# Matmul groups cut to follow the weight casts piece by piece

**Profile.** One profiled execution on the slowest core, in us unless ns is written; L12 is line 12 of the kernel. 1 busy time (PEld: TensorE's weight loads), 2 busy tenths in 40 slices (PEclk: granted clock), 3 DMA queues, 4 the chain that ended last, 5 costly groups with the idle time before them and its releaser, 6 DMA issues.

```text
span 1366.0 us, 13873 instructions; the slowest of 8 cores (1356.1 to 1366.0 us)
## 1 busy us (share of the span) xinstructions
PE 966.8 (71%) x4000; PEld 394.9 (29%) x4000; DVE 533.7 (39%) x1209; ACT 434.2 (32%) x820; POOL 116.6 (9%) x136
## 2 busy tenths in 40 slices
PE   0314878777777787777778777778787777777875
PEld 0101333332333333223333332233333323333332
DVE  1123444433433444344334443433444434344442
ACT  1222333323323333223333333233333232333332
POOL 3100000000000000000000000000000000000000
PEclk9855787777778777777778777787877777787777
DMA  3761000000000000000000000000000000000000
GB/s 99 244 213 55 32 16 31 32 16 31 32 32 32 16 32 31 16 32 32 31 32 16 31 23 25 31 32 32 18 30 32 16 31 32 31 32 16 32 16 16
DMA packets 17295, 53.91 MB, mean 39 GB/s; under 512 B 3044, under 2 KB 3300, under 8 KB 17222
## 3 DMA queue, kind: packets, MB, share of 16 engines
q1 hardware_dynamic: 12032, 40.11, 8.5%
q10 hardware_dynamic: 3462, 6.63, 1.6%
q0 software_dynamic: 1728, 6.29, 1.3%
HBM read 36.12 MB, written 16.91 MB: 39 GB/s over the span
## 4 chain that ended last, share of the span: by engine, by line
PE 31%; DVE 22%; issue 16%; ACT 15%; DMA 12%; POOL 2%; DVEq 1%; ACTq 1%; POOLq 0%; SPq 0%
PE pv L591 8%; PE pq L674 5%; DVE wstf L689 4%; PE pal L745 4%; PE pk L674 4%; DMA selc<-pzs 3%; PE pw L745 3%; DMA pzs<-pzt 3%; ACT L766 3%; ACT bsc L766 2%; ACT xnt_h L467 2%; DVE bsc L680 2%; DVE ncsf L754 2%; DVE bsc L768 2%; DVE xnf L531 2%
## 5 line engine op out<-in xcount | busy, mean ns | idle before, releaser
L774 POOL TENSOR_TENSOR xb<-bsc,xb 128x1024 f32<-128x1024 f32 x32 | 76.3, 2384 | 763.8 <-DVE bsc L771 763.8
L745 PE MATMUL pal<-wo_h,yt_h 128*128 128x512 bf16 x256 | 119.3, 620 | 17.9 <-ACT yt_h L732 13.2
L428 PE MATMUL pv<-wv_h,xnt_h 128*128 128x512 bf16 x512 | 118.2, 385 | 8.6 <-ACT wv_h L340 8.6
L591 PE MATMUL pv<-wb_h,xnt_h 128*128 128x512 bf16 x512 | 117.0, 382 | 0.0
L674 PE MATMUL pq<-selc,bmptp 9*128 9x512 f32 x64 | 65.3, 1121 | 61.5 <-DMA selc<-pzs 61.5
L513 PE MATMUL pq<-wq_h,xnt_h 128*128 128x512 bf16 x256 | 67.2, 385 | 44.6 <-ACT wq_h L340 27.4
L680 DVE TENSOR_TENSOR bsc<-pq,m0r 128x512 f32<-128x512 f32 x32 | 22.1, 691 | 193.4 <-PE pq L674 193.4
L745 PE MATMUL pw<-wo_h,yt_h 128*128 128x512 bf16 x256 | 83.8, 459 | 4.8
L543 ACT ACT_TABLE_LOAD x31 | 39.8, 1283 | 128.8 <-DVE nmx L540 128.8
L768 DVE TENSOR_TENSOR bsc<-bsc,pal 128x512 f32<-128x512 f32 x32 | 22.0, 688 | 145.9 <-ACT bsc L766 145.9
L689 DVE TENSOR_REDUCE wstf<-bsc 128x128 f32<-128x1024 f32 x32 | 59.9, 1872 | 26.4 <-ACT bsc L686 26.4
(11 more groups left out here) (158 smaller groups left out, 1366.5 us busy)
## 6 DMA issues: line engine op xcount, KB each, us to landing
xb<-x SPq DMA_DIRECT2D x32, 512.0 KB, 3.5
out<-xb SPq DMA_DIRECT2D x32, 512.0 KB, 2.7
stg<-wv POOLq DMA_DIRECT2D x3, 512.0 KB, 5.9
stg<-wo POOLq DMA_DIRECT2D x3, 512.0 KB, 5.7
stg<-wk POOLq DMA_DIRECT2D x2, 512.0 KB, 5.9
xb<-wv SPq DMA_DIRECT2D x2, 512.0 KB
stg<-wb SPq DMA_DIRECT2D x2, 512.0 KB, 5.4
stg<-wb POOLq DMA_DIRECT2D x2, 512.0 KB, 4.6
```

Source lines behind the costliest of these rows:

```text
L428: last = e.matmul(dest_ap, xnth(k), wh[:, co:co + nblk], start=(k == 0), stop=(k == KCH - 1 and extra is None))
L591: last = e.matmul(dst, xnth(k), T["wb_h"][:, co:co + 512], start=(k == 0), stop=False)
L745: last = e.matmul(dst, T["yt_h"][:, k * 128:(k + 1) * 128], T["wo_h"][:, co:co + 512], start=(k == 0), stop=(k == KCH - 1))
L774: E("pool", lambda e, xt=xt: e.tensor_tensor(xt[:], T["bsc"][:], xt[:], op=ALU.add), reads=[T["bsc"], xt], writes=[xt])
```

**Timings so far.**

| | us |
|---|---|
| time, median of 2 runs | 1366.96 |
| the profiled execution's own time | 1367.78 |
| its span, slowest core | 1366.0 |
| TensorE busy, 4000 matmuls | 966.8 (71%) |
| VectorE busy | 533.7 (39%) |
| ScalarE busy | 434.2 (32%) |
| mean granted TensorE clock of that core | 0.773 of 2.4 GHz |

**Reference program.**

```
xn = _layernorm(x)                      # x: (16, 2048, 1024)
q = xn @ W_q.T;  k = xn @ W_k.T         # 512 columns each
b = (q * k).sum(-1) * SCALE             # per head, 8 heads of 64
alpha = xn @ W_alpha_w.T + W_alpha_b    # 512 columns
a = -softplus(alpha).sum(-1)
v = xn @ W_v.T                          # 1024 columns
y = recurrence over t of (a, b, v)      # decayed sum, normalised
s = y @ W_o.T                           # 1024 columns
u = xn @ base_w.T + base_b + 2 * lora(xn)
out = x + s * silu(u)
```

**Change tried.** The casts of the weights now write regions of the bf16 tiles (`c0`, `c1`, ...) in place of whole tiles, so that a cast no longer follows the one before it. The products read the region that they need: q, k and alpha in groups of two matmuls, v, base and output in groups of one. Every group is an operation of its own for the emitter, with a read of its region and a write of the same PSUM tile. The product `rm` stays one group.

```diff
--- before.py
+++ after.py
@@ -339,11 +339,11 @@
                         E("act", lambda e, stg=stg, co=co, dname=dname:
                           e.activation(out=T[dname + "_h"][:, co:co + 1024], in_=stg[:],
                                        func=AF.Copy),
-                          reads=[stg], writes=[T[dname + "_h"]])
+                          reads=[stg], writes=[(T[dname + "_h"], f"c{k0}")])
                     else:
                         E("dve", lambda e, stg=stg, co=co, dname=dname:
                           e.tensor_copy(T[dname + "_h"][:, co:co + 1024], stg[:]),
-                          reads=[stg], writes=[T[dname + "_h"]])
+                          reads=[stg], writes=[(T[dname + "_h"], f"c{k0}")])
                     widx += 1
 
             def prep_w16(dw, dname):
@@ -418,21 +418,36 @@
             return T["xnt_h"][:, k * 128:(k + 1) * 128]
 
         def proj_group(dest_ap, dest_res, wname, co_fn, nblk, extra=None,
-                       extra_reads=()):
+                       extra_reads=(), split=None):
             wh = T[wname + "_h"]
 
-            def g(e):
-                last = None
-                for k in range(KCH):
-                    co = co_fn(k)
-                    last = e.matmul(dest_ap, xnth(k), wh[:, co:co + nblk],
-                                    start=(k == 0),
-                                    stop=(k == KCH - 1 and extra is None))
-                if extra is not None:
-                    last = extra(e)
-                return last
-            reads = [T["xnt_h"], wh] + list(extra_reads)
-            E("pe", g, reads=reads, writes=[dest_res])
+            if split is None:
+                def g(e):
+                    last = None
+                    for k in range(KCH):
+                        co = co_fn(k)
+                        last = e.matmul(dest_ap, xnth(k), wh[:, co:co + nblk],
+                                        start=(k == 0),
+                                        stop=(k == KCH - 1 and extra is None))
+                    if extra is not None:
+                        last = extra(e)
+                    return last
+                reads = [T["xnt_h"], wh] + list(extra_reads)
+                E("pe", g, reads=reads, writes=[dest_res])
+                return
+            for k0 in range(0, KCH, split):
+                def g(e, k0=k0):
+                    last = None
+                    for k in range(k0, k0 + split):
+                        co = co_fn(k)
+                        last = e.matmul(dest_ap, xnth(k), wh[:, co:co + nblk],
+                                        start=(k == 0),
+                                        stop=(k == KCH - 1 and extra is None))
+                    return last
+                E("pe", g, reads=[T["xnt_h"], (wh, f"c{k0}")], writes=[dest_res])
+            if extra is not None:
+                E("pe", lambda e: extra(e), reads=list(extra_reads),
+                  writes=[dest_res])
 
         import os as _os
         TRB = _os.environ.get("KERN_TRBATCH", "1") == "1"
@@ -506,17 +521,19 @@
             zlast = T[f"zlast{s}"]
 
             for part in range(2):
-                def qmm(e, part=part):
-                    last = None
-                    for k in range(part * 4, part * 4 + 4):
-                        co = k * 512
-                        last = e.matmul(T["pq"][:], xnth(k), T["wq_h"][:, co:co + 512],
-                                        start=(k == 0), stop=(k == KCH - 1))
-                    return last
-                E("pe", qmm,
-                  reads=[(T["xnt_h"], f"h{part}"), T["wq_h"]],
-                  writes=[T["pq"]])
-            proj_group(T["pk"][:], T["pk"], "wk", lambda k: k * 512, 512)
+                for j in range(2):
+                    k0 = part * 4 + j * 2
+                    def qmm(e, k0=k0):
+                        last = None
+                        for k in (k0, k0 + 1):
+                            co = k * 512
+                            last = e.matmul(T["pq"][:], xnth(k), T["wq_h"][:, co:co + 512],
+                                            start=(k == 0), stop=(k == KCH - 1))
+                        return last
+                    E("pe", qmm,
+                      reads=[(T["xnt_h"], f"h{part}"), (T["wq_h"], f"c{k0}")],
+                      writes=[T["pq"]])
+            proj_group(T["pk"][:], T["pk"], "wk", lambda k: k * 512, 512, split=2)
             proj_group(T["t0"][:, 0:16], T["t0"], "rm", lambda k: k * 16, 16,
                        extra=lambda e: e.matmul(T["t0"][:, 0:16], T["ones2"][:], T["rb2"][:],
                                                 start=False, stop=True),
@@ -524,7 +541,7 @@
             proj_group(T["pal"][:], T["pal"], "wal", lambda k: k * 512, 512,
                        extra=lambda e: e.matmul(T["pal"][:], T["ones2"][:], T["wab2"][:],
                                                 start=False, stop=True),
-                       extra_reads=[T["ones2"], T["wab2"]])
+                       extra_reads=[T["ones2"], T["wab2"]], split=2)
 
             E("dve", lambda e: e.tensor_copy(T["xnf"][:, 0:512], T["pq"][:]),
               reads=[T["pq"]], writes=[(T["xnf"], "sa")])
@@ -557,8 +574,10 @@
             E("dve", lambda e: e.tensor_scalar_mul(T["midf"][:], T["t0"][:, 8:16], 2.0),
               reads=[T["t0"]], writes=[T["midf"]])
 
-            proj_group(T["pv"][:, 0:512], (T["pv"], "h0"), "wv", lambda k: k * 1024, 512)
-            proj_group(T["pv"][:, 512:1024], (T["pv"], "h1"), "wv", lambda k: k * 1024 + 512, 512)
+            proj_group(T["pv"][:, 0:512], (T["pv"], "h0"), "wv",
+                       lambda k: k * 1024, 512, split=1)
+            proj_group(T["pv"][:, 512:1024], (T["pv"], "h1"), "wv",
+                       lambda k: k * 1024 + 512, 512, split=1)
 
             E("act", lambda e: e.activation(out=T["xnf"][:, 0:512], in_=T["pal"][:], func=AF.Exp),
               reads=[T["pal"]], writes=[(T["xnf"], "sa")])
@@ -583,17 +602,15 @@
             E("act", lambda e: e.activation(out=T["eat"][:], in_=T["t1"][0:8, 0:128], func=AF.Exp),
               reads=[T["t1"]], writes=[T["eat"]])
             for hf in range(2):
-                def ubase(e, hf=hf):
-                    dst = T["pv"][:, hf * 512:(hf + 1) * 512]
-                    last = None
-                    for k in range(KCH):
-                        co = k * 1024 + hf * 512
-                        last = e.matmul(dst, xnth(k), T["wb_h"][:, co:co + 512],
-                                        start=(k == 0), stop=False)
-                    return last
-                E("pe", ubase,
-                  reads=[T["xnt_h"], T["wb_h"]],
-                  writes=[(T["pv"], f"h{hf}")])
+                for k0 in range(KCH):
+                    def ubase(e, hf=hf, k0=k0):
+                        dst = T["pv"][:, hf * 512:(hf + 1) * 512]
+                        co = k0 * 1024 + hf * 512
+                        return e.matmul(dst, xnth(k0), T["wb_h"][:, co:co + 512],
+                                        start=(k0 == 0), stop=False)
+                    E("pe", ubase,
+                      reads=[T["xnt_h"], (T["wb_h"], f"c{k0}")],
+                      writes=[(T["pv"], f"h{hf}")])
             E("pe", lambda e: e.transpose(T["t0"][0:8, 0:128], T["bq"][:], T["idf"][:]),
               reads=[T["bq"], T["idf"]], writes=[T["t0"]])
             E("act", lambda e: e.activation(out=T["ebt"][:], in_=T["t0"][0:8, 0:128], func=AF.Exp,
@@ -737,18 +754,15 @@
 
             for hf, bank in [(0, SBANKS[0]), (1, SBANKS[1])]:
                 for part in range(2):
-                    def smm(e, hf=hf, bank=bank, part=part):
-                        dst = T[bank][:]
-                        last = None
-                        for k in range(part * 4, part * 4 + 4):
+                    for k in range(part * 4, part * 4 + 4):
+                        def smm(e, hf=hf, bank=bank, k=k):
                             co = k * 1024 + hf * 512
-                            last = e.matmul(dst, T["yt_h"][:, k * 128:(k + 1) * 128],
+                            return e.matmul(T[bank][:], T["yt_h"][:, k * 128:(k + 1) * 128],
                                             T["wo_h"][:, co:co + 512],
                                             start=(k == 0), stop=(k == KCH - 1))
-                        return last
-                    E("pe", smm,
-                      reads=[(T["yt_h"], f"h{part}"), T["wo_h"]],
-                      writes=[T[bank]])
+                        E("pe", smm,
+                          reads=[(T["yt_h"], f"h{part}"), (T["wo_h"], f"c{k}")],
+                          writes=[T[bank]])
 
             for hf, bank in [(0, "t0"), (1, "t1")]:
                 E("dve", lambda e, hf=hf, bank=bank, ncf=ncf: e.scalar_tensor_tensor(
```

**Effect.** New time over old: 1.3612, so slower.

The change made the kernel slower by 36%: 1.3612 times the time before, with a 95% interval from 1.3556 to 1.3667. By that ratio the time is 1862 us against 1367.59 us. The median of all eleven runs is 1875.24 us; it is higher because it counts disturbed runs, which the ratio leaves out. The prediction was 1814 us, with a range from 1740 to 1980 us.

A forecast was written before the change was run, and what follows sets the result against it. TensorE was taken to be on the path of every chunk, with each new wait on its own count adding time. 1367 + 435 (waits) - 20 (weight preparation) + 32 (low clock) = 1814 us, range 1740 to 1980 us.

The forecast's parts named there:

- The price of 0.30 us a wait: In q's cut matmuls of the kernel before: each wait on TensorE's own count costs 0.30 us at the full granted clock.
- The waits lie on the path: TensorE is on every chunk's path with two small slacks, so new waits cost 13.6 us a chunk, 435 us in all.
- 0.66 us of slack: Before the transpose of av, which waits 0.66 us; taken off the 6.9 us of q, k, alpha and v waits.
- The clock's share: In each chunk, sparser matmuls may keep the clock at 1.2 GHz longer: about 1 us a chunk, 32 us.
- 0.39 us of slack: At the transposes after the output product, which wait 0.39 us for VectorE; taken as 0.4 off the output's 3.6 us.
- the far side of the prediction: Clock low all through: some 90 matmuls a chunk take 0.21 us more each, 600 us in all; no separate chance given.
- The gain of the weight preparation: Casts stop waiting across engines and transfers (share 0.65 over 85 us) follow closer: 20 us back, at most 30.
- The rival: Own-count waits already met, cuts free, only preparation's gain left: about 1342 us; chances 0.01 within 2%, 0.01 faster beyond.

**Why the prediction was right, and where it fell short.**

**The main cause of the loss is TensorE waiting for itself.** The change cut each product into more groups, and the emitter makes a group wait for the last writer of its PSUM tile, which is the group just before it on the same engine. TensorE then stands still between matmuls. With the groups kept and these waits taken away, the kernel took 1359.43 us (ratio 0.993 to the kernel before); with them, about 1862 us. More groups and more counts by themselves cost nothing: sixteen matmuls took 3.63 us, cut and counted or not.

**The price of 0.30 us a wait was right.** The prediction had read it from the one cut that q already had before: q's eight matmuls took 2.19 us, k's uncut eight 1.89 us. After the change a matmul with a wait costs that much more than one in a stream, at both clocks: 0.525 us against 0.218 us at 2.4 GHz, 0.73 us against 0.43 us at 1.2 GHz. The Trainium skill, page "TensorE: Matmul & The Clock Gate", section "Step-by-step: what each phase is for", says that the drain of a matmul overlaps the next one and that a stream therefore costs only its columns. By that rule the trace agrees: uncut streams of 512 columns take 0.218 us a matmul, and it fits the rule that a matmul with a wait takes longer. The same page, section "Single matmul latency", gives a constant of about 166 ns (2.4 GHz) to 183 ns (1.2 GHz) on top of the columns for a lone matmul. The measured 0.31 us is larger. Besides the end of the matmul it holds the wait for the count and a weight load that can't start early; how it divides was not measured.

**The waits lie on the path.** The prediction gave v and base 8.4 us a chunk less 0.66 us of slack. These two cut alone made the kernel 249 us slower, 7.8 us a chunk, where their 28 waits at 0.305 us less the slack make 7.9. So beyond that slack hardly anything hid them.

**The clock's share was set too low.** The prediction put the longer time at 1.2 GHz at 1 us a chunk, 32 us. With the output product alone cut, the kernel was 172 us slower; its 12 waits less 0.39 us of slack make 105 us (3.27 us a chunk), and the other 67 us, 2.1 us a chunk, are the low clock. The product starts at 1.2 GHz. Before, TensorE was busy for 2.85 of 3 us there and the clock rose 3.9 us after the start. After the change TensorE pauses after each of these matmuls (busy for 8.80 of 11 us), the clock stays at 1.2 GHz for the whole product and the eight transposes take 1.91 us instead of 1.06. The rows make about the same: seven of the sixteen output matmuls had run after the rise, 0.21 us shorter each, and the transposes lose 0.85 us, an estimate of 2.3 us a chunk. Where the clock is already high, as in v and base, the same waits did not bring it down (with these two alone cut, the granted clock was 1.00 over their 16 us; one early chunk in which it fell is told in the last section), so the far side of the prediction, the low clock all through, did not come about.

**The gain of the weight preparation was set too high, at 20 us.** With the casts' regions alone the kernel took 1358.48 us, 10 us less than the 1368.27 us of the kernel before. The casts do stop waiting for each other, but then they wait for transfers: 10.64 us before one of ScalarE's casts of v, where 3.79 us for VectorE's cast had been. The transfers ran at a share of 0.65 and 213 GB/s before, and at 0.78 and 237 GB/s in this kernel. Transfers of v weights issued by GpSimd took 8.8 us to land instead of 5.9. The step that failed was reading the DMA engines' busy share of 0.65 as room for 20 us: with the buffers asked for sooner, most transfers took longer to land. What holds them at a share of 0.78 was not tried.

**The products' earlier start brought nothing.** Before, q waited 27 us for ScalarE's casts and started at 40.05 us; reading pieces, it starts at 31.16 us. But in the first chunk VectorE and ScalarE take the products' results only after all their casts, which stand before them in the same queues: VectorE first reads q at 109.93 us before and at 100.28 us after, each time right behind its last cast. The cast regions alone gave a ratio of 0.9927, and the regions with the finer reads, without the new waits, 0.993.

**The sum.** Measured parts: v and base 249 us, output with the clock 172 us, preparation minus 10 us, together 411 us. The ratio of the whole change makes 494 us. The 83 us that are left belong to q, k and alpha, which were not run alone; their nine waits at 0.305 us over 32 chunks make 88 us. That share is by subtraction, not measured. The forecast of 447 us more was 47 us too low, by 35 us of clock and 10 us of preparation. The rival, that the waits are met in time and only the gain is left (1342 us), fell: every matmul with a wait took 0.30 us more, and the chunks grew by nearly all of it.

**What to carry to other kernels.**

Within one engine that executes in order, a wait on its own count for a write after a write is not bookkeeping: it stops the stream, here for 0.31 us on matmuls of 0.22 us. Before a dependency is made finer, count the waits that the emitter will add in the steady state, multiply by the price of one that the trace already holds, and set it against a gain that comes once. If the one-time gain is wanted, take the part of the edit that makes it, here the two lines on the casts.

**What was not expected of the hardware.**

A count on every matmul costs no time inside a stream: 16 matmuls with 16 counts took 3.63 us, as with two. The Trainium skill, page "TensorE: Matmul & The Clock Gate", section "The cost: per-tile semaphore tail", tells of increments that queue up at about 26 ns each. The section speaks of small matmuls that run side by side in the array. By that rule 14 more of them would add about 0.4 us, an estimate from the page; with matmuls of 512 columns one behind the other the trace shows nothing of it.

With the same waits the clock did different things. With v and base alone cut, the v product began at 2.4 GHz, and with a wait behind nearly every matmul the clock stayed there over the 16 us of both products. With the output product alone cut, that product began at 1.2 GHz, and with the same waits the clock did not rise until the transposes were over, where before it had risen 3.9 us after the product began. Why it rose there and not earlier was not tried.

The product itself does not decide it, nor do the waits alone. In the first chunk of the kernel after, the base product began at 1.2 GHz, and its sixteen matmuls stay 0.73 us apart to the end, where in a later chunk, from 937.09 us, they start 0.525 us apart at 2.4 GHz. And once the clock fell in the middle of a product: in the second chunk v began at 2.4 GHz with matmuls 0.53 us apart, and from 159.08 us on they are 0.70 to 0.74 us apart, with no other pause between them. Here are the window of the first base product (busy time of PE, PEld, DVE, ACT, POOL, then granted clock, DMA share, GB/s) and v's matmuls around that fall (start us, us):

```profile
105.40:116.50 11.10, 9.00 (x17) 1.66 (x17) 0.60 (x2) 0.27 (x1) 0.00 (x0) 0.50 0.01 1
```

```profile
158.55 0.38 PE L443 MATMUL pv<-wv_h,xnt_h 128*128 128x512 bf16 x1
159.08 0.55 PE L443 MATMUL pv<-wv_h,xnt_h 128*128 128x512 bf16 x1
159.78 0.58 PE L443 MATMUL pv<-wv_h,xnt_h 128*128 128x512 bf16 x1
```

So a stream with these waits can hold the clock, miss its rise, or lose it; what decides between them no run here settles. In the kernel before, whose base product is uncut, the clock in the first chunk was 0.52 from 115 to 118 us, where that product began, and 1.00 from 118 to 120 us.
